# Patch stages merged with the image resident in SBUF, a split last stage, and reordered token work

## The diff under test

Five parts:

1. Cut, mix and fold become one stage, `phase_work`. The sizes are worked in the order 8, 12, 4. DVE and ACT cut size 8 first. POOL cuts size 12 meanwhile, cuts size 4 and places the folded size 8 between its own work on the chunks of size 12, and folds size 12 during the chunks of size 4. DVE and ACT place size 4 at the end and each halve a part of the shared rows and columns.
2. The image `xc` is written by the join stage straight into an SBUF tensor that stays allocated; `xc_chan` and its store and load are gone. The folded size 4 (in the image's place) and size 12 stay in SBUF for the last stage; only size 8 is stored (`folded_8`).
3. In sizes 4 and 8 the two side taps move from ACT and POOL: one to PE, one to DVE.
4. The last stage works both images in one turn, one in partitions 0 to 63 and one in 64 to 127, by matmuls of 64 rows in three steps over the channels. It has 16 turns instead of 32 and two slots instead of four.
5. In the token stage, PE does the ranks ahead of the next transposes, ACT does the exponentials of a block in that block's own period ahead of the copies of the next, and DVE does the one-hots and probabilities ahead of the query norms.

```diff
@@ tokens @@
                     if back:
                         probs_turned(i - 1)
+                        ranks(i - 1, mid)
                     if ahead:
                         x_turned(i + 2, k, turn)
                     if front:
                         xhat_turned(i + 1)
                     if back:
-                        ranks(i - 1)
                         looked_up(i - 1, front)
...
-                    if back:
-                        act.wait_ge(s_m, b + 1)
-                        for t in range(TT):
-                            ins = nc.scalar.activation(e[:, t, :], pS[:, t, :], ACT.Exp, ...)
-                        ins.then_inc(s_e, 1)
                     if mid:
                         act.wait_ge(s_q, i + 1)
...
+                    if mid:
+                        act.wait_ge(s_m, i + 1)
+                        for t in range(TT):
+                            ins = nc.scalar.activation(e[:, t, :], pS[:, t, :], ACT.Exp, ...)
+                        ins.then_inc(s_e, 1)
+                    if front:
                         act.wait_ge(s_xb, j + 1)
...
                         categories(b)
+                    if back:
+                        onehots(b)
+                        probabilities(b)
                     if mid:
                         ve.wait_ge(s_s, i + 1)
                         query_norms(i)
-                    if back:
-
-                        onehots(b)
-                        probabilities(b)
@@ join @@
-                    nc.scalar.activation(xc[:, q % 2, :], pC[:, q % 2, :], ACT.Identity, bias=bc[:, 0:1]).then_inc(s_xc, 1)
-                    act.wait_ge(s_xc, at0 + 1)
-                    act.dma_start(rows[:, (q % Q) * 4:(q % Q + 1) * 4, :], xc[:, q % 2, :]...)
+                    rows = d.image[at0, 0:H, 0:W].rearrange("c (t y) x -> c t y x", y=TY)[:, t0:t0 + 4, y, :]
+                    nc.scalar.activation(rows, pC[at0, q % 2, :].rearrange("p (t x) -> p t x", x=W), ACT.Identity,
+                                         bias=bc[at0, 0:1]).then_inc(s_xc, 1)
@@ cut, mix, fold -> work @@
-        PE_TAPS = (4, 1, 7)
-        DVE_TAPS = (0, 2, 6, 8)
+        PE_TAPS = {4: (4, 1, 7, 3), 8: (4, 1, 7, 3), 12: (4, 1, 7)}
+        DVE_TAPS = {4: (5, 0, 2, 6, 8), 8: (5, 0, 2, 6, 8), 12: (0, 2, 6, 8)}
+        ORDER = (8, 12, 4)
...
+        def cut_eight(eng, copy, half):          # DVE half 0, ACT half 1
+            for t in range(4):
+                eng.wait_ge(cut8_out[half], 16 * (t + 1))
+                for r in range(2):
+                    src, _ = pixels(image, 8, 4 * t + 2 * half + r)
+                    ins = copy(by_pixel(batch[:, half, r * ROW8:(r + 1) * ROW8], 8), src)
+                ins.then_inc(s_cut8[half], 1)
...
+                for y in range(18):              # POOL: cut of size 12
+                    half = y % 2
+                    if y >= 2:
+                        gp.wait_ge(tile_out[half], 16 * (y // 2))
+                    for x0 in (0, 10):
+                        src, cols = pixels(image, 12, y, x0)
+                        ins = nc.gpsimd.tensor_copy(by_pixel(tile[:, half, cols], 12), src)
+                    step(ins)
+                    gp.dma_start(flat(d.u, 12)[:, y * ROW12:(y + 1) * ROW12], tile[:, half, :])...
...
+                for n in range(chunks(nw)):      # POOL: chunks of size 12
...
+                    nc.gpsimd.tensor_tensor(lq, lq, rq, ALU.add).then_inc(s_both, 1)
+                    gp.wait_ge(s_z, done + n + 1)
+                    nc.gpsimd.tensor_tensor(yw, yw, left[:, half, :, :], ALU.add).then_inc(s_p, 1)
+                    if n < 16:
+                        cut_four(n)
...
+                    elif 20 <= n < 36:
+                        place_eight(n - 20)
...
+                for y in range(18):              # POOL: fold of size 12
+                    gp.wait_ge(tile_in[half], 16 * (4 + y // 2 + 1))
+                    for x0 in (0, 10):
...
+                        if y < 10 and x0 == 0:
+                            step(nc.gpsimd.tensor_copy(dst, src))
+                        else:
+                            step(nc.gpsimd.tensor_tensor(dst, dst, src, ALU.add))
...
+                place_four(act, copy, 1)         # ACT and DVE at the end
+                act.wait_ge(s_fold, 1)
+                halved(shared_rows(5, 11)).then_inc(s_half[1], 1)
+                act.wait_ge(s_half[1], 1)
+                halved(shared_cols(60, H))
@@ last @@
-                                for k in range(2):
-                                    mm = nc.tensor.matmul(pO[:, bank, :], w3[:, k, m * KC:(m + 1) * KC],
-                                                          x[:, slot, k, q * 512:(q + 1) * 512], start=(k == 0), stop=(k == 1))
+                            for j in range(J):   # J = 3
+                                for b in range(B):
+                                    rows = slice(b * CB, (b + 1) * CB)
+                                    mm = nc.tensor.matmul(pO[0:KC, q, b, m, :], w3[rows, j, m, :],
+                                                          x[rows, slot, j, q * 512:(q + 1) * 512], start=(j == 0), stop=(j == J - 1))
...
-                        nc.vector.tensor_tensor(x[:, slot, :, :], x[:, slot, :, :], f[:, slot, :, :], ALU.add).then_inc(s_x, 1)
+                    nc.vector.tensor_tensor(part[0], part[0], d.image[:, rows, 0:W], ALU.add)
+                    nc.vector.tensor_tensor(x[:, slot, 1, :], x[:, slot, 1, :], f[:, slot, :], ALU.add)
+                    nc.vector.tensor_tensor(part[2], part[2], d.field[:, rows, 0:W], ALU.add).then_inc(s_x, 1)
```

More of the change, by code:

```diff
@@ L396, in xhat_turned, with ranks @@
                     mm.then_inc(s_xb, 1)
-                def ranks(b):
+                def ranks(b, mid=True):
+                    if mid:
+                        te.wait_ge(s_sq, b + 3)
                     te.wait_ge(s_rk, b + 1)
@@ L707, in period @@
                         statistics(i + 1)
+                    if first:
+                        places(0)
                     if tail:
@@ L733, in _ @@
                 totals(0)
+                period(NB + 2, NB % XB, past=1, first=True)
                 with ve.Fori(HALF, LOOPS) as ii:
-                    for c in range(2, XB + 2):
-                        period(ii * XB + c, c - 2, past=1)
-                for i in range(XB * LOOPS + 2, BLOCKS - 1):
+                    for c in range(3, XB + 3):
+                        period(ii * XB + c, (c - 2) % XB, past=1)
+                for i in range(XB * LOOPS + 3, BLOCKS - 1):
                     period(i, (i - 2) % XB, past=1)
@@ L1790, in phase_join @@
         o_x1 = [sem(f"o_x1{k}") for k in range(2)]
-        o_xc = [sem(f"o_xc{k}") for k in range(2)]
-        CON = 6
+        CON = 7
         TURNS = TY
@@ L2048, in window_parts, with phase_work, ps @@
     return parts
-def phase_cut(nc, sems, a, d):
+def phase_work(nc, sems, a, d):
     with ExitStack() as mem:
         def sb(name, shape, dt=F32):
-            return mem.enter_context(nc.sbuf_tensor("c_" + name, shape, dt))
+            return mem.enter_context(nc.sbuf_tensor("w_" + name, shape, dt))
+        def ps(name, shape, dt=F32):
+            return mem.enter_context(nc.psum_tensor("w_" + name, shape, dt))
         def sem(name):
[L2059 to L2116, removed]
@@ L2150, in phase_mix @@
         bp = sb("bp", [P, 1])
-        diag = sb("diag", [P, len(PE_TAPS), P])
+        diag = sb("diag", [P, max(len(t) for t in PE_TAPS.values()), P])
         u = sb("u", [P, UB, BIG])
-        y = sb("y", [P, 2, BIG])
+        y_ = sb("y", [P, 2, BIG])
         acc = sb("acc", [P, 2, BIG])
-        left = sb("left", [P, 2, BIG])
-        right = sb("right", [P, 2, BIG])
+        KK = window(12)[1] ** 2
+        left = sb("left", [P, 2, AT_ONCE[12], KK])
+        right = sb("right", [P, 2, AT_ONCE[12], KK])
+        ROW12 = window(12)[1] * 144
+        tile = sb("tile", [P, 2, ROW12])
+        batch = u[:, :, :].rearrange("p (h n) x -> p h (n x)", h=2)
         ysum = sb("ysum", [P, 2, 4])
@@ L2180, in phase_mix @@
         a_out = [sem(f"a_out{k}") for k in range(2)]
+        s_cut8 = [sem(f"s_cut8{k}") for k in range(2)]
+        cut8_out = [sem(f"cut8_out{k}") for k in range(2)]
+        in4 = [sem(f"in4{k}") for k in range(2)]
+        s_used4 = [sem(f"s_used4{k}") for k in range(2)]
+        s_gp = sem("s_gp")
+        tile_out = [sem(f"tile_out{k}") for k in range(2)]
+        tile_in = [sem(f"tile_in{k}") for k in range(2)]
+        s_cut = sem("s_cut")
+        s_eight = sem("s_eight")
+        f8_out = sem("f8_out")
+        s_fold = sem("s_fold")
+        s_half = [sem(f"s_half{k}") for k in range(2)]
         def chunks(nw):
@@ L2187, in each @@
             done = 0
-            for j, nw in enumerate(WINDOWS):
-                yield j, nw, AT_ONCE[nw], window(nw)[1] ** 2, done
+            for nw in ORDER:
+                yield WINDOWS.index(nw), nw, AT_ONCE[nw], window(nw)[1] ** 2, done
```

(150 more changed lines are left out.)

307 lines of the change are left out of this document (115 added, 192 removed).

## The computation

```python
# layer 0, per token (only what the change reorders)
q = xn @ wq_w + wq_b                       # xn: layer-normed tokens
sim = softmax(normalized(q) @ normalized(k).T * scale)
x_atd = sim @ v
tk_id = argmax(sim)                        # category of a token; tokens are sorted by it
...
# layer 1
xc = _conv1x1(x, w1, b1)                   # 192 -> 64 channels
for nw in (4, 8, 12):
    s = H // nw                            # 32, 16, 10
    k = s + H % nw                         # 32, 16, 18
    hi = (arange(nw) * s)[:, None] + arange(k)[None, :]
    patches = xc[:, :, hi][..., hi]
    u3 = patches.transpose(0, 1, 3, 5, 2, 4).reshape(N, C * k * k, nw * nw)
    u4 = u3.reshape(-1, C, k, k)           # the memory is read anew in windows
    a = _se(_conv1x1(u4, w2, b2), wse1, wse2) + _dwconv3x3(u4, wpos, bpos)
    p = a.reshape(N, C, k, k, nw, nw).transpose(0, 1, 4, 2, 5, 3)
    folded = zeros.at[:, :, hidx, widx].add(p)
    out_list.append(folded / cnt)
out = _conv1x1(concatenate(out_list, axis=1) + x, w3, b3)
```

## Baseline

| what | value |
|---|---|
| time, median of 3 | 7201.33 us (7196.51 to 7213.65) |
| profiled execution, its own time | 7218.84 us |
| profiled execution, span | 7217.2 us |
| mean granted clock of TensorE | 0.873 |
| busy: PE, DVE, ACT, POOL | 80%, 50%, 38%, 22% |
| DMA | 1181.54 MB, 164 GB/s over the span |

### Its profile

How to read it: one execution, slowest core, us unless ns; L and a number is a source line. 1 busy time by engine, 2 the same in 40 slices (tenths; PEclk the granted TensorE clock), 3 DMA queues, 4 the chain that set the end, 5 groups by cost and what they waited for, 6 DMA issues and landing times. The chain is left out here.

```text
span 7217.2 us, 105307 instructions
## 1 busy us (share of the span) xinstructions
PE 5756.3 (80%) x35534; PEld 4223.5 (59%) x35596; DVE 3583.9 (50%) x8303; ACT 2706.7 (38%) x5733; POOL 1573.1 (22%) x1856
## 2 busy tenths in 40 slices
PE   6676666899999999988888888987988924999029
PEld 3444444577777777677676776776777812465013
DVE  5777776655555555532232232223454424988343
ACT  3443343355555555533242342300000025887103
POOL 0005652842000000021101101102222202655001
PEclk8776667899999999989999999967999967999569
DMA  3333462355444430088778778746787765554879
GB/s 89 91 93 82 136 175 57 101 164 153 114 115 115 115 88 28 24 223 254 225 217 255 220 220 260 220 146 171 209 230 210 207 179 189 137 131 130 244 209 321
DMA packets 1034680, 1181.54 MB, mean 164 GB/s; under 512 B 245777, under 2 KB 872088, under 8 KB 1011098
## 3 DMA queue, kind: packets, MB, share of 16 engines
q1 hardware_dynamic: 757552, 921.20, 43.6%
q0 software_dynamic: 69984, 173.33, 8.0%
q10 hardware_dynamic: 206858, 83.18, 5.1%
HBM read 733.16 MB, written 504.50 MB: 171 GB/s over the span
## 5 line engine op out<-in xcount | busy, mean ns | idle before, releaser
L1704 DVE TENSOR_TENSOR f_g<-f_g,f_h 128x2048 f32<-128x2048 f32 x98 | 224.6, 2292 | 860.6 <-ACT f_g L1647 860.6
L1903 PE MATMUL j_p<-j_w,j_s 128*128 128x192 f32 x3072 | 567.9, 337 | 100.0 <-DMA j_std<-summed_pixels 100.0
L1903 PEld LDWEIGHTS j_p<-j_w,j_s 128*128 128x128 f32 x3072 | 525.0, 197 | 125.7 <-DMA j_std<-summed_pixels 102.9
L1260 DVE TENSOR_REDUCE a_mxs<-a_pS 128x4 f32<-128x1024 f32 x256 | 313.4, 1224 | 522.3 <-PE a_pS L1099 522.3
L1417 POOL DMA_DIRECT2D f_side<-f_h x392 | 230.4, 595 | 1554.2 <-ACT f_h L1639 751.8
L1194 ACT ACTIVATE a_eT<-a_pT 128x512 f32<-128x512 f32 x512 | 305.2, 596 | 695.0 <-PE a_pT L1108 695.0
L1596 PE MATMUL f_pB<-f_h,f_TB 32*128 32x240 f32 x1568 | 458.3, 414 | 127.1 <-DMA f_side<-f_h 54.1
L1647 ACT ACTIVATE f_g<-f_pB 128x2048 f32<-128x2048 f32 x98 | 183.9, 1877 | 846.3 <-DMA summed_pixels<-f_g 511.9
L1186 ACT ACTIVATE a_e<-a_pS,a_nmx 128x256 f32<-128x256 f32 x1024 | 473.9, 474 | 31.5 <-DVE a_nmx L1261 18.6
L1600 PE MATMUL f_pB<-f_side,f_TB 25*128 25x256 f32 x1568 | 482.8, 430 | 0.0
L1598 PE MATMUL f_pB<-f_side,f_TB 24*128 24x256 f32 x1568 | 482.8, 430 | 0.0
(11 more groups left out here) (293 smaller groups left out, 12550.6 us busy)
## 6 DMA issues: line engine op xcount, KB each, us to landing
summed_pixels<-f_g SPq DMA_DIRECT2D x98, 1024.0 KB, 12.1
j_s<-summed_pixels SPq DMA_DIRECT2D x128, 768.0 KB
tile_weights<-taps_flat SPq DMA_DIRECT2D x128, 392.0 KB
f_xn<-xhat_tiles SPq DMA_DIRECT2D x98, 512.0 KB, 4.0
f_TA<-tile_weights SPq DMA_DIRECT2D x98, 512.0 KB, 10.4
f_TB<-ring_weights SPq DMA_DIRECT2D x98, 512.0 KB, 12.0
f_g<-xhat_tiles SPq DMA_DIRECT2D x96, 512.0 KB, 4.0
ring_weights<-taps_flat SPq DMA_DIRECT2D x112, 392.0 KB
```

The lines of the kernel that those rows point to most:

```text
L1903: nc.tensor.matmul(dst, s[:, n % 2, px, c, b * P:(b + 1) * P], w2[:, c, :], start=(c == 0), stop=False)
```

## Measured

The edit saved 5.0% of the run time.

The changed kernel takes 6849.78 us (median of 4 runs, 6836.45 to 6854.38) against 7204.12 us: a ratio of 0.9495, 95% interval 0.9479 to 0.9511. It is 354 us faster; 541 us were forecast (7201 to 6660 us), and the time lies above the range. The two traces shown here differ by 368 us, as the one before is of an execution of 7218.84 us and the one after of 6851.36 us.

A forecast was written before the change was run, and what follows sets the result against it. The stages were taken to stand one behind another, each counting fully. From 7201 us, 375 (merged stage), 42 (last stage), 120 (tokens) and 5 (join) came off, giving 6659: predicted 6660 us, range 6540 to 6790.

The forecast's parts named there:

- the prediction's largest term: Merged cut, mix and fold: most cutting, folding and their transfers gone or beside the chunks, saving 375 us.
- Together about 820 us: Join's last row to last stage's first output: forecast at about 820 us, against 1196 us before.
- The 40 us of ends: Merged stage: ends estimated to stay exposed for 40 us.
- Cutting size 8: Start of the merged stage: this cut estimated to stay exposed for 55 us.
- Mixing: Merged stage: mixing the windows, 600 us before, was to take 665 us.
- The two taps moved to TensorE and VectorE: Mixing sizes 8 and 4: one more VectorE tap per chunk, adding 23 us and as much again in size 4.
- POOL's extra copies: Mixing: POOL's copies between the chunks of size 12 were to add some 20 us.
- Placing size 4 and halving: End of the merged stage: estimated to stay exposed for 60 us.
- The fold of size 12: POOL in the merged stage: about 107 us, more if strides cost, hidden behind the chunks of size 4.
- Strided copies and adds at four times POOL's plain add: Slower case, merged stage: cutting and folding size 12 take 430 us each, kernel about 7340 us; chance of slower 0.03.
- 384 of the same length take 167 us ... saving 42 us: Last stage: fewer matmuls, 222.9 us before; about 200 us with waits for transfers with two slots.
- 120 us saved: Token stage: VectorE's waits, 84 us for exponentials and 66 us for ranks, shrink as both come earlier.

## Looking back

### Why the prediction had the direction and missed the size

The main cause of the measured outcome is the merged stage: the work and the transfers of the cut and the fold no longer stand alone on the path. From the join's last row to the last stage's first output pass 890 us instead of 1196 us, 306 of the 368 us between the two traces. Mixing the windows itself became 85 us longer, so 391 us of cutting and folding left the path. Two parts of these are known. The first is overlap on POOL: with its cut and its fold of size 12 (the 12 x 12 windows) made to wait for their turn, all data staying in SBUF, this stretch grew by 153 us and the kernel took 6993.6 us instead of 6849.8 us. The second is read from the trace of the kernel before and was not tested alone: for 50 us it loaded the image and for 50 us it stored the fold's last result while no engine computed, and both are gone with the data kept in SBUF. The other 138 us, among them cutting size 4 and placing size 8 beside the windows, were not separated. It is not the bytes as such: with 23.6 MB copied in HBM beside the windows of size 12, nearly all the traffic that the change saved, the kernel took 6880.8 us.

So the mechanism of the prediction's largest term, work that is gone or runs beside the windows, was right. Its terms add up to 542 us, and three of its steps account for 169 of the 174 us by which the 368 us fall short.

**"Together about 820 us" for cut, mix and fold: 890 us measured, 70 us too low.** Its terms:

- The 40 us of ends were 70 us: 35 us from the join's last row to the first copy of the cut, and 35 us from the halving of the shared rows and columns to the first output. In the latter TensorE waits for 192 bias values that were issued beside 4.2 MB of loads. That loading them first would save it was not tried.
- Cutting size 8 took 73 us and not 55. VectorE's copies of 1,024 elements took 3.15 us each in the mean (1.03 to 6.07 us) beside POOL's copies; before the change, with POOL idle, such copies took 1.03 us, so eight of them account for 17 of the 18 us. At the stage's end it shows again: four copies of 512 elements took 5.25 and 4.87 us beside POOL's adds, and 1.92 us once POOL had ended. POOL was not stilled in a run of its own. ScalarE's took 1.96 us as before (1.93 us). The Trainium skill says in "GPSIMD Engine Reference", section "Key points", that POOL shares its SBUF interfaces with VectorE and contends with VectorE's instructions in a two-port mode or with two SBUF inputs. The trace agrees in that these copies took three times as long; their mode it does not show.
- Mixing took 685.5 us and not 665. The one store of 8.4 MB among the chunks made a hole of 20 us; cut into sixteen stores on the same queue, the mixing took 662.7 us and the kernel 6827.6 us. The Trainium skill says in "DMA: Bandwidth & Descriptors", section "Queues, rings and completion order", that each DMA engine consumes a ring's descriptors in order; the 26.5 us that SyncE's next two issues took, elsewhere 1.25 us, agree. The two taps moved to TensorE and VectorE cost what was forecast in size (53 us for 46), but the reason given, VectorE's extra tap, is only half of it: a chunk (the windows mixed in one go) of size 4 went from 7.62 to 9.24 us, of which TensorE's products for the taps and the channel mix alone take 9.1 us (1.98 + 3.52 + 3.62), and VectorE waits 1.6 us in each. That leaves 9 us, where 20 us were forecast for POOL's extra copies.
- Placing size 4 and halving, 60 us, took 61.5. The fold of size 12, 107 us "more if strides cost", took about 141 us with its loads and ended some 20 us before the placing did, so it was hidden as forecast. Strided copies and adds at four times POOL's plain add, which the prediction named as the way to end slower, did not come: POOL's copies took 1.9 ns and its adds 2.8 ns an element, against 2.3 ns for the plain add.

**"384 of the same length take 167 us ... saving 42 us" in the last stage: no saving, 221.3 us from first to last output against 219.1 us.** There are two errors in this step. The first is the count. The 512 matmuls of the row before are 256 of the program, each shown as two instructions; 384 of the program are 768 in the trace. One behind the other at 0.435 us (222.9 us / 512) they would take 334 us; they took 184 us, or 168 us with more slots, so one starts every 0.22 us, half the time of the 96-row ones, though each still lasts 589 ns (592 ns before). Those of the two images work in different row halves of the array; that this makes the difference was not tested by itself. The Trainium skill describes matmuls that run at once in different rows of the array in "TensorE: Matmul & The Clock Gate", section "Part 3: Packing small matmuls — row/col tiling"; the trace agrees. So the 167 us forecast for TensorE are near the 168 us measured by luck: twice the instructions, at half the spacing. The second error is the two slots, which the prediction named and priced far too low, and they set the time: VectorE waited 164 us for loads, and the stage moved 231 GB/s instead of 323. With four slots of half the size, the same bytes and the same SBUF, the first to last output took 163.7 us instead of 221.3 us and the kernel 6767.3 us.

**"120 us saved" in the token stage: 64.5 us.** The step summed two waits of VectorE, 84 us for the exponentials and 66 us for the ranks, as if what waits less ends earlier. Both fell, the first to 16.9 us for another cause and the second to 3.7 us, and the stage did not gain by it. The exponentials now stand on ScalarE ahead of the copies that free a PSUM tensor for TensorE's looked-up values, and VectorE waits 98 us for those. These products also became slower: their median went from 593 ns to 1057 ns (shortest 592, longest 1169 ns in both), and with the exponentials put back it is 592 ns again. With the exponentials alone put back the stage ended at 1164.5 us, with the ranks put back too at 1166.4 us, against 1163.9 us. So the gain of 62 us is there with neither move, and belongs to what is left: VectorE makes the one-hots and probabilities ahead of the query norms, and takes the totals later. In that kernel its waits for the exponentials and the ranks are as before (83 and 63 us), and its wait for the norms fell from 55.9 to 13.0 us. In a period in the middle of the stage VectorE's round takes 16.19 us instead of 17.03 us, and the wait of 0.74 us for the norms is gone from it. That makes 43 of the 62 us likely to be this wait; VectorE's order was not put back by itself, and the other 19 us stay open.

The join was said to gain 5 us and gained 10. That the kernel gets faster was never in doubt: the merged stage alone gives five sixths of the gain.

### What to carry to other kernels

A wait on an engine's row is worth its length only if nothing else is due at the same moment. Before counting it, follow what is moved in front of what, and ask which buffer that later work frees. Look in a trace for stretches in which no engine computes: a transfer there costs its full length, while bytes beside busy engines cost little (35 us for 47 MB here, against 50 us for 8.4 MB). When slots are redrawn, ask how soon one comes free: here two large slots stopped the loads where four of half the size kept them going, and a bulk store belongs in pieces between the small transfers of its queue. In the trace, count a kind of instruction against the program's own count before using its mean.

### What the runs showed of the hardware

- A float32 matmul of the program shows as two instructions. With 512 columns, those of 96 rows start 0.435 us apart, and those of 64 rows in alternate halves of the array 0.22 us apart (768 in 168 us), while each lasts 592 and 589 ns.
- VectorE's copy of 1,024 float32 elements takes 1.03 us alone and 3.15 us in the mean beside POOL's copies. VectorE's multiply-adds into PSUM on 289 columns kept their mean of 518 ns, POOL working beside them before and after.
- A store of 8.4 MB in runs of 512 bytes delays the next issue on the same queue by 26.5 us; in sixteen pieces the delay is gone.
- 47 MB of extra HBM traffic (23.6 MB read and as much written) beside compute at 182 GB/s raised the rate to 228 GB/s and cost 35 us in the merged stage; ScalarE, which issued it, stood 50 us for its issues. A load and a store of 8.4 MB with nothing beside them took 50 us each, at 168 GB/s.
